# Unread bf16 products in TensorE's idle time at the heads and ends of the stages of a twelve-stage decoder kernel

## What was changed

A new helper issues bf16 products of the 128x128 identity with the constant tile `ones` (read as bf16) into a PSUM bank that nothing reads before it is written anew; nobody waits for them and they signal nobody. They are put in three places: 4 to 16 of 512 columns behind the last products of L0x, L0f, L1f, L2a, L2x and L2f; up to 7 of 512 columns ahead of and behind the row transposes in the heads of L0f, L1a, L2a, L2x and L2f; and one of 256 columns between each two row transposes in the heads of L0f, L1a, L2a, L2x, L2f and L3a. In L2f the last ten wait until the DMA that reads the experts' rows back (L2f_G<-tokens_out) has landed, which is also what VectorE's last sums wait for.

```diff
-def ln_tensor(nc, pe, m, q, banks, src=None, rows=range(B)):
+def unread_products(nc, m, bank, n, columns=512):
+
+    ones = m.ones[:, :].bitcast(BF16)
+    for _ in range(n):
+        nc.tensor.matmul(bank[:, 0:columns], m.ident16[:, :], ones[:, 0:columns], start=True, stop=True,
+                         skip_group_check=True)
+
+
+def ln_tensor(nc, pe, m, q, banks, src=None, idle=None):
...
-    for b in rows:
+    for b in range(B):
         pe.wait_ge(q.norm, b + 1)
         nc.tensor.transpose(banks[b // HB][:, (b % HB) * T:(b % HB + 1) * T], src[:, b, :],
                             m.ident[0:T, 0:T]).then_inc(q.xT, 1)
+        if idle is not None and b < B - 1:
+            unread_products(nc, m, idle, 1, 256)
...
@@ slot_attention (L0x), end of the TensorE stream
                         gates_of_slots(i)
+                unread_products(nc, m, pS[:, 0, :], 16)
...
@@ mixture_golden (L0f), head and end
-                ln_tensor(nc, pe, m, q, [pG[:, 0, :], pG[:, 1, :]])
+                unread_products(nc, m, pU[:, 0, :], 3)
+                ln_tensor(nc, pe, m, q, [pG[:, 0, :], pG[:, 1, :]], idle=pU[:, 0, :])
...
                     down(n)
+                unread_products(nc, m, pU[:, 0, :], 16)
...
@@ attention_regrouped (L1a), head
-                ln_tensor(nc, pe, m, q, [pT[:, 0, :], pT[:, 1, :]])
+                unread_products(nc, m, pY[:, 0, :], 5)
+                ln_tensor(nc, pe, m, q, [pT[:, 0, :], pT[:, 1, :]], idle=pY[:, 0, :])
+                unread_products(nc, m, pY[:, 0, :], 2)
...
@@ attention_wide (L2x), head and end
-                ln_tensor(nc, pe, m, q, [pE[:, 0, :], pE[:, 1, :]])
+                unread_products(nc, m, pO, 3)
+                ln_tensor(nc, pe, m, q, [pE[:, 0, :], pE[:, 1, :]], idle=pO)
...
                 project(B - 1)
+                unread_products(nc, m, pS[:, 0, :], 5)
...
@@ attention_fixed_keys (L2a), head and end
-                ln_tensor(nc, pe, m, q2, [pT[:, 0, :], pT[:, 1, :]], m.XN2)
+                ln_tensor(nc, pe, m, q2, [pT[:, 0, :], pT[:, 1, :]], m.XN2, idle=pY[:, 0, :])
+                unread_products(nc, m, pY[:, 0, :], 3)
...
+                unread_products(nc, m, pS[:, 0, :], 4)
                 token_major(1)
+                unread_products(nc, m, pS[:, 0, :], 8)
...
@@ mixture_top1 (L2f), head and end
-                ln_tensor(nc, pe, m, q2, [pC[:, 0, :], pC[:, 1, :]], XE[:, :, 0:D])
+                unread_products(nc, m, pY[:, 0, :], 4)
+                ln_tensor(nc, pe, m, q2, [pC[:, 0, :], pC[:, 1, :]], XE[:, :, 0:D], idle=pY[:, 0, :])
+                unread_products(nc, m, pY[:, 0, :], 3)
...
+                pe.wait_ge(s_g, 16)
+                unread_products(nc, m, pC[:, 0, :], 10)
...
@@ attention_delta_rule (L3a), head
-                ln_tensor(nc, pe, m, q2, [pA[:, 0, :], pA[:, 1, :]], m.XN2)
+                ln_tensor(nc, pe, m, q2, [pA[:, 0, :], pA[:, 1, :]], m.XN2, idle=pD[:, 0, :])
...
@@ ffn_quantised (L1f), end
                     last.then_inc(s_yy, 1)
+                unread_products(nc, m, pG[:, 0, :], 7)
```

## The program it belongs to

```python
x = x + _L0_attn_ref(_layernorm(x, axis=-1), ...)
x = x + _L0_xattn_ref(_layernorm(x, axis=-1), ctx_1024, ...)      # slot attention with a GRU
x = x + _L0_ffn_ref(_layernorm(x, axis=-1), ...)                  # 8 gated experts, all computed
x = x + _L1_attn_ref(_layernorm(x, axis=-1), ...)
x = x + _L1_xattn_ref(_layernorm(x, axis=-1), ctx_1024, ctx_1024, ...)
x = x + _L1_ffn_ref(_layernorm(x, axis=-1), ...)                  # fake-quantised
x = x + _L2_attn_ref(_layernorm(x, axis=-1), ...)                 # squared relu against fixed keys
x = x + _L2_xattn_ref(ctx_1024, _layernorm(x, axis=-1), ...)
x = x + _L2_ffn_ref(_layernorm(x, axis=-1), ...)                  # top-1 experts
x = x + _L3_attn_ref(_layernorm(x, axis=-1), ...)                 # delta rule
x = x + _L3_xattn_ref(_layernorm(x, axis=-1), ctx_1024, ctx_1024, ...)
x = x + _L3_ffn_ref(_layernorm(x, axis=-1), ...)
```

## The kernel as it stood

| | |
|---|---|
| median of 3 runs | 1086.23 us (1080.92 to 1089.77) |
| profiled execution, its own time | 1093.9 us |
| span of the profiled execution | 1092.1 us, mean granted TensorE clock 0.875 |
| TensorE busy | 892.2 us (82%) |
| VectorE busy | 741.2 us (68%) |
| ScalarE busy | 584.0 us (53%) |

### Profiler output for the unedited kernel

The page is one execution under the profiler, slowest core; times in us unless marked ns, Lnnn a source line. Parts: engine busy times, 40 slices in busy tenths (PEclk is TensorE's granted clock), DMA queues, the critical chain, the costliest instruction groups (busy, mean ns, idle before and its releaser), DMA issues. The chain is left out here.

```text
span 1092.1 us, 18233 instructions
## 1 busy us (share of the span) xinstructions
PE 892.2 (82%) x6163; PEld 553.9 (51%) x6163; DVE 741.2 (68%) x2034; ACT 584.0 (53%) x1772; POOL 243.0 (22%) x357
## 2 busy tenths in 40 slices
PE   5997999999696264499669698794778999999997
PEld 3346999999464131345443386392662233333333
DVE  6568778777475697375776555514557899889853
ACT  5784777787323100243535244541353777777784
POOL 5003455555200123133030000332501111111110
PEclk9698999999898686599766699896895899999999
DMA  8600000000002600100001001661112011111000
GB/s 224 161 23 1 2 2 2 1 2 2 1 0 38 84 0 9 21 2 2 1 20 35 1 1 36 184 144 34 36 27 68 2 27 28 27 27 22 2 1 16
DMA packets 76184, 35.81 MB, mean 33 GB/s; under 512 B 35236, under 2 KB 74571, under 8 KB 76092
## 3 DMA queue, kind: packets, MB, share of 16 engines
q1 hardware_dynamic: 73724, 33.61, 13.9%
q0 software_dynamic: 896, 0.63, 0.2%
q10 hardware_dynamic: 1472, 0.41, 0.2%
HBM read 24.42 MB, written 11.05 MB: 32 GB/s over the span
## 5 line engine op out<-in xcount | busy, mean ns | idle before, releaser
L493 DVE TENSOR_REDUCE L3x_NMP<-L3x_pM 128x1 f32<-128x361 f32 x384 | 178.2, 525 | 19.9 <-PE L3x_pM L726 19.0
L647 ACT ACTIVATE L3x_E<-L3x_pS 128x400 f32<-128x400 f32 (+1 forms) x375 | 164.5, 509 | 47.2 <-PE L3x_pS L750 46.1
L726 PE MATMUL L3x_pM<-ctx_tm 64*128 64x361 bf16 x384 | 103.5, 340 | 14.0 <-DVE L3x_NMP L493 9.2
L750 PE MATMUL L3x_pS<-ctx_tm 64*128 64x400 bf16 (+1 forms) x375 | 105.3, 350 | 1.6 <-POOL ctx_tm L437 1.2
L1859 ACT ACTIVATE L0x_E<-L0x_E,ctx_r 128x100 f32<-128x100 f32 x288 | 105.2, 370 | 1.4 <-DVE L0x_E L1739 1.4
L726 PEld LDWEIGHTS L3x_pM<-ctx_tm 64*128 64x128 bf16 x384 | 30.2, 96 | 109.4 <-DVE L3x_NMP L493 90.1
L767 PE MATMUL L3x_pO<-L3x_E,CT 128*32 128x400 f32 (+1 forms) x768 | 85.1, 515 | 0.6 <-ACT L3x_E L647 0.4
L1973 PE MATMUL L0x_pS<-L0x_QS,CT 128*128 128x100 f32 x576 | 69.3, 278 | 0.0
L1668 POOL TENSOR_TENSOR L0x_E<-L0x_E,L0x_RZ 128x1200 f32<-128x1200 f32 x24 | 52.6, 2194 | 72.2 <-DVE L0x_RZ L1764 72.2
L1985 PE MATMUL L0x_pU<-ctx_tm,L0x_E 128*100 128x129 f32 x576 | 67.8, 273 | 1.1 <-POOL L0x_E L1668 1.1
L1973 PEld LDWEIGHTS L0x_pS<-L0x_QS,CT 128*128 128x128 f32 x576 | 67.4, 195 | 0.2 <-ACT L0x_QS L1851 0.2
(11 more groups left out here) (684 smaller groups left out, 2105.4 us busy)
## 6 DMA issues: line engine op xcount, KB each, us to landing
ctx_tm<-in_ctx SPq DMA_DIRECT2D x8, 704.0 KB
ctx_tm<-key_terms SPq DMA_DIRECT2D x16, 270.8 KB, 4.2
key_terms<-ctx_tm SPq DMA_DIRECT2D x42, 90.2 KB
ctx_tm<-in_L_ffn_wi SPq DMA_DIRECT2D x4, 512.0 KB, 8.0
ctx_tm<-in_L_ffn_wo SPq DMA_DIRECT2D x4, 512.0 KB
ctx_tm<-query_terms SPq DMA_DIRECT2D x16, 75.0 KB, 3.6
slots_in<-L2a_zeros SPq DMA_DIRECT2D x8, 129.0 KB
L2f_XS<-slots_in SPq DMA_DIRECT2D x4, 258.0 KB, 3.2
```

The source lines that it names most:

```text
L493: nc.vector.tensor_reduce(NMP[:, p, i // NC4, a, i % NC4:i % NC4 + 1], v, AX.X, ALU.max, negate=True).then_inc(s_mr, 1)
L647: nc.scalar.activation(E[0:r, n % EB, :], score_bank(n)[0:r, 0:NG * T], ACT.Exp, scale=SCALE8).then_inc(s_e, 1)
L726: nc.tensor.matmul(pM[:, n % 3, 0:CW], key_rows(QS, a)[:, b, p, 128 * x:128 * x + 128], key_rows(KS, a)[:, b % KB, c, p, :], start=True, s ...
L750: nc.tensor.matmul(score_bank(n)[0:NW[k], 0:NG * T], key_rows(KS, a)[:, b % KB, k % 4, p, 128 * (k // 4):128 * (k // 4) + NW[k]], key_rows ...
```

## Timing with the edit

About level: a run takes 0.47% less time than it did.

| | before | after |
|---|---|---|
| median | 1082.82 us (20 runs, 1080.47 to 1091.47) | 1079.46 us (20 runs, 1074.53 to 1088.00) |
| ratio, 95% interval | | 0.9953 (0.9934 to 0.9973) |
| profiled execution, its own time | 1093.9 us | 1077.9 us |
| span, mean granted TensorE clock | 1092.1 us, 0.875 | 1076.1 us, 0.906 |

The kernel is faster by half a per cent. The ratio of 0.9953 stands for 5 us (its interval for 3 to 7); the two medians themselves are 3.4 us apart, a quotient of 0.9969, which lies in that interval. The two profiled executions differ by 16 us; the one of the kernel before is longer than any of its 20 runs, and the one of the kernel after is shorter than its median. So the two traces show at least three times the effect, and nothing may be read from a single pair of them.

What follows compares the result with a forecast made beforehand. It took VectorE's sums and norms to bound stage borders, with TensorE at 1.2 GHz setting the pace behind them. Terms summed to 13.7 us, cut to about 11 for cold entries: 1086.2 to 1075 us, range 1066 to 1085.

Steps and rivals of the forecast that it cites:

- L0f, 2.5 us forecast: Cold 6 us at this stage's head: TensorE busy for 6.00 of 6, so near 2.5 us comes back.
- L1a, 0.7: Short cold head of this stage, with ScalarE's copies and the regroup DMA next: 0.7 us back.
- L2a, 3.5: Cold 18 us in this stage: VectorE and ScalarE need 10.08 and 9.06, so not half returns, 3.5 us.
- L2x, 4: Cold 9 us in this stage: TensorE busy 8.42, little beside it, a second cold 4 us behind; 4 us back.
- L2f, 2: Cold 12 us in this stage: DMA carries 335 GB/s and VectorE is busy 9.08, so 2 us back.
- L3a, 1: Cold 7 us at this stage: ten products ahead may lift the clock; TensorE busy 6.13, VectorE 5.03; 1 us back.
- cold products that hold back the turns: Six heads: clock falls anyway, seven products between transposes add 1.6 us each, giving 1096 us; slower by over 1%: 0.07.

## Review

### Why the prediction was right in direction and about twice too large

**What moved the time is the clock, as said.** The prediction saw nothing in the change but the clock. With every added product cut to 8 columns, the same instructions in the same places, the time stayed at that of the kernel before (ratio 1.0008, 0.9979 to 1.0037). With all columns it was 0.9953 (0.9934 to 0.9973) in 20 runs and 0.9933 (0.9911 to 0.9955) in 10 runs on another chip, some 5 and 7 us. The Trainium skill, "TensorE: Matmul & The Clock Gate", section "What's actually happening", says that throttled is the default state and that activity releases it; by that rule work in the array is what counts and not the number of instructions, and the 8-column kernel agrees.

**The size: a gain of 11 us was forecast, 5 to 7 were measured.** The measured 1079.46 us lie in the stated range of 1066 to 1085, in part by luck: the starting point of 1086.23 us was a median of three runs, and 20 runs gave 1082.82. "Faster by over 1%", held likelier (0.51) than "within 1%" (0.42), did not come. The step that failed is the pricing: cold stretches of one trace were added up as time that comes back. The terms, one by one ("behind the root" counts from the ScalarE root with which a stage's layer norm begins; where two numbers stand, they are of two traces of one program):

- *L0f, 2.5 us forecast, 1.18 measured (51.74 to 50.56 us, in two traces of either kernel).* What failed is that TensorE, busy for 6.00 of 6 cold us, was taken to set the pace. Of the six cold microseconds only the router's logits are on the path (2.72 us before, 1.62 after). From them a chain of small steps over ScalarE and VectorE and a table load of 1.28 us leads to the first silu, and the gate and up products have time beside it: TensorE now waits 1.84 us behind them. They have it only while the cold stretch is no longer than it was: with added products behind the stages' last work alone, the clock was down until 11.8 us behind the root instead of 8.6, the silu started as early as before, and the stage took 0.85 us more.
- *L1a, 0.7.* The first copy of its products comes 5.26 us behind the root before and 4.64 after, the copies that wait for the first keys' DMA start at 22.88 and 22.67 before, at 22.46 and 22.13 after. Near what was said. The rest of L1a's length varies by 3 us in one and the same program (114.51 and 117.78).
- *L2a, 3.5.* Missed. The 18 us at 0.53 were one execution's: the unchanged kernel, traced again, had L2a at 36.25 us instead of 38.83, and the changed kernel has 36.49 and 36.18. Its head loses the clock in both traces, after 3.55 and 2.02 us without work ahead of L2a's first turns. With 13 more products in that hole L2a took 34.26 us at a clock of 0.95, in one trace: there was something to win, and the change as it stood did not win it.
- *L2x, 4.* Gained, but not each time: 69.88 and 67.42 us before, 67.32 and 64.39 after. Behind its first scores TensorE waits 2.91 us for the first exponentials, in the kernel before and in the kernel after alike. In one trace of the kernel after the clock fell there and the second scores ran at 0.55, so that what the head had won was given back in part; in the other it held.
- *L2f, 2.* The routing's products end 11.2 us behind the root before and 9.5 after, 1.7 us, by the same kind of chain as in L0f. The whole stage went from 78.23 and 76.24 us to 73.56 and 72.55. The rest lies in the products of the first experts, which run right behind a wait of TensorE: between the two traces nearest to their medians (76.24 and 72.55 us) the granted clock 28 to 34 us behind the root was 0.51 before and 1.00 after. In a run with the added products behind the stages' last work alone it was 1.00 there as well, with the routing as late as before, and L2f took 73.33 us; but it was 1.00 in the longest L2f too (78.23 us). So 1.7 us are followed, and that the change brings the rest is not shown.
- *L3a, 1.* Nothing: 59.79 and 61.60 us before, 61.30 and 61.47 after. The ten products behind L2f lift the clock for a moment (1.00 over the first 2 us behind the root), and it is at 0.50 again 4 us behind the root.

**The rival, cold products that hold back the turns, is real, and part of the shortfall.** It was priced at 1.6 us a head. With the heads' products alone, and L0f's head cold, the first silu started 10.39 us behind the root instead of 9.32, a cost of 1.07 us there. And in one of three traces in which L0f had its end and its head filled, the clock fell within the head all the same (that kernel had three more products in L0f, but behind the point of the fall): L0f then took 53.50 us, 1.8 more than before the change, where it takes 1.2 less if the clock holds. So the mean gain of L0f is below the 1.2 us of its good executions. How often it falls isn't known from three traces. The same page of the Trainium skill, section "What's actually happening", says that the gate's watch isn't aligned with the program, so that the same kernel counts a different number of slow products from run to run; the trace agrees, with L0f at 50.56 and 53.50 us under the same head and L2x at 67.32 and 64.39 under the same program.

The measured outcome's main cause, then: unread products hold TensorE's clock at 2.4 GHz over borders where it had dropped to 1.2; cut to 8 columns they bring nothing. As far as two traces of each kernel tell, that shortens L0f by 1.2 us and L2f's routing by 1.7 through the small products that start a chain, and L2x by 2.8 us in the mean. The large cold stretches that the prediction added up were partly one execution's luck (L2a), partly beside the path (L0f's gate products), partly still cold (L2a, L3a).

### What to carry to other kernels

Take the length of a cold stretch from at least two executions before you put a price on it, and price only the products in it that something waits for; a TensorE that is busy all through and cold may still be off the path. Filling a border can be worth something only as a whole: in L0f the end alone cost 0.85 us and the head alone 1.83 us, in one trace each, and both together won 1.18 in two traces and lost 1.8 in a third, where the clock fell all the same. After a head has become faster, look for the next wait of TensorE behind it, where the clock can fall again (2.91 us in L2x), and compare stages, not spans: a stage that repeats to 0.01 us shows an effect of 1 us which the whole kernel's runs, 10 us apart, can't.

### What the runs showed of the hardware that was not expected

Turns alone can lift the clock. In the kernel after, L1f's TensorE did nothing but turn fp32 tiles from 521.9 to 527.0 us (the row turns, then the context's), after 2.17 us without work, and the granted clock went from 0.50 to 1.00 at about 526.3 us:

```profile
520.00:522.00 2.00, 0.09 (x1) 0.09 (x1) 1.82 (x9) 1.02 (x3) 0.00 (x0) 0.50 0.00 0
522.00:524.00 2.00, 2.00 (x9) 1.48 (x10) 1.97 (x8) 0.49 (x1) 0.00 (x0) 0.50 0.02 4
524.00:526.00 2.00, 2.00 (x11) 1.78 (x10) 2.00 (x8) 1.21 (x3) 0.00 (x0) 0.50 0.00 0
526.00:528.00 2.00, 1.97 (x14) 1.42 (x13) 1.52 (x10) 1.62 (x4) 0.00 (x0) 0.92 0.00 0
```

The Trainium skill, "TensorE: Matmul & The Clock Gate", Part 4 (PE-mode transpose), says that in transpose mode the full clock does not engage. Here it did, with fp32 turns against the identity, written with `nc.tensor.transpose`. The rows call them MATMUL and do not tell whether that mode was on; for turns written like this the measurement decides.

The unchanged kernel's median was 1082.82 us in one set of 20 runs and 1089.96 and 1089.98 us in two others of 25 and 19, a difference of 0.7%, as large as the change's effect or larger; its cause stays open. Only ratios within one set are worth anything at this size.
